# A two-layer local-attention block around full attention on eight cores: all eight PSUM banks, no filler matmuls, token-shifted projections, new queue orders

### What does this kernel compute?

```python
# x: (16, 256, 128) f32
def ffn(x):                              # two layers
    for l in range(2):
        h = shift_token(x)               # channels 64..127 come from the token before
        q, k, v = split(h @ wqkv[l], 3)  # 8 heads of 64
        q, k = l2norm(q) * q_scale[l], l2norm(k) * k_scale[l]
        q, k = rotary_xpos(q, k)
        x = x + local_attention(q, k, v) @ wo[l]     # windows of 64 and the window before
        h = layernorm(shift_token(x)) * ln_g[l] + ln_b[l]
        a, g = split(h @ w1[l] + b1[l], 2)           # 341 each
        x = x + (a * gelu(g)) @ w2[l] + b2[l]
    return x
x = x + 0.5 * ffn(layernorm(x))
x = x + full_attention(layernorm(x))     # 16 heads of 8, causal, biases
x = x + 0.5 * ffn(layernorm(x))
```

### What was edited?

Biases and norm parameters are loaded as rows and turned by one transpose (`COLS`) instead of by many loads of single columns. The k and v weights of layer 0 are loaded from ScalarE's queue. The output projections (`WO`, `W2`) write the shifted layout: channels 0 to 63 and 64 to 127 are separate matmuls with token columns one apart, and VectorE adds 128 rows at once. `W2`'s bias is a row of its weights. The last `W2` of each local block gives token rows and adds the state by identity matmuls, and the step `XADD` is gone. `WO` may begin with the first token tile, `W2` with the first hidden chunk, `V` with half of its turned probabilities. The order of the three matmuls of a split is new. `hidden` has two buffers, `o_t` its own, `parts` 6 instead of 8. The fillers are gone and their bank is used. All lists are written anew, and stream 1 goes first. The core of the diff:

```diff
-POOL_BANKS = BANKS - 1
 UNITS_KEPT = 4
 TURNED_KEPT = 3
-ROPES = 8
+ROPES = 6
+SUMS_KEPT = 16
...
-STATE.0.0.0.0.0 STATE.1.0.0.0.1 Q.0.0.1.0.2 Q.0.0.3.0.3 Q.0.0.0.0.4 Q.0.0.2.0.5 VAL.0.0.0.0.6 VAL.0.0.1.0.0
...
+STATE.0.0.0.0.0 STATE.1.0.0.0.1 COLS.0.0.0.0.1 Q.1.0.1.0.0 Q.1.0.0.0.2 Q.0.0.1.0.3 Q.1.0.3.0.1 VAL.0.0.0.0.4
...
+def low_weights_of(step, part):
+
+    kind, _, ph, n = step
+    if part == 0 and kind in ("Q", "VAL"):
+        x = "v" if kind == "VAL" else QKV[n % 2]
+        return made((f"{x}_lo", QKV_LAYER[PHASES[ph][1]]))
+    if part == 0 and kind == "W1":
+        return made(("w1_lo", DENSE_LAYER[PHASES[ph][1]]))
+    if part == 0 and kind in ("QF", "VALF"):
+        return made(("wf_lo", 0))
     return []
+
...
-        gelu = hidden = sb("hidden", [P, HC, T])
+        hidden = sb("hidden", [P, HIDDEN, HC, T + 2])
...
-        zeros = sb("zeros", [P, 512], BF16)
-        unread = psum("unread")
...
+                elif group == "rows":
+                    sp.wait_ge(rows_cleared, 1)
+                    pieces = a["L0_ffn_b1"].rearrange("l (h q) -> (l h) q", h=2)
+                    for n in range(HC):
+                        sp.dma_start(rows[n:2 * 2 * HC:HC, 0:HID_ROWS[n]], pieces[:, P * n:P * n + HID_ROWS[n]]).then_inc(rows_loaded, 16)
+                    for x, src in (("g", a["L0_ffn_ln_g"]), ("b", a["L0_ffn_ln_b"]),
+                                   ("v", a["L0_attn_bv"].rearrange("(o c) -> o c", o=1))):
+                        at = ROWS[x]
+                        sp.dma_start(rows[at:at + src.shape[0]], src).then_inc(rows_loaded, 16)
+                    for x in "qk":
+                        dst = rows[ROWS[x]:ROWS[x] + CHUNKS].rearrange("c (j b d) -> c j b d", b=PAD_D // FULL_D, d=FULL_D)
+                        src = a[f"L0_attn_b{x}"].rearrange("(j c d) -> c j d", c=CHUNKS, d=FULL_D)
+                        for b in range(len(PARTS)):
+                            sp.dma_start(dst[:, :, b], src).then_inc(rows_loaded, 16)
                 elif group == "w1":
...
-            def add_to_state(s, bank, dst, bias):
-                for rows, at in ((slice(0, HALF), 0), (slice(HALF, C), 1)):
-                    old = state[s][rows, at:at + T]
-                    new = dst[rows, :] if dst is not None else old
-                    if bias is None:
-                        last = nc.vector.tensor_tensor(new, bank[rows, 0:T], old, ALU.add)
-                    else:
-                        last = nc.vector.scalar_tensor_tensor(out=new, in0=bank[rows, 0:T], scalar=bias[rows], in1=old,
-                                                              op0=ALU.add, op1=ALU.add)
-                last.then_inc(sems["state_ready"], 1)
-
             def dense(step, part):
...
+                    before = ROPE_BEFORE[step]
+                    if before is not None:
+                        dve.wait_ge(sems["bank_filled"], count("bank_filled", ("R",) + before[1:]))
...
-                    if kind == "WO":
-                        add_to_state(s, bank, None, None)
+                    if kind == "WO" or kind == "W2" and not is_last(step):
+                        nc.vector.tensor_tensor(state[s][:], bank[:, 0:T + 1], state[s][:], ALU.add).then_inc(sems["state_ready"], 1)
...
-                    if kind == "XADD":
+                    if kind == "W2" and is_last(step):
...
+            for m in (1, 2):
+                cols = slice(INNER * m, INNER * (m + 1))
+                act.dma_start(raw_qkv[:, 0, cols], a["L0_ffn_wqkv"][0, :, cols]).then_inc(entry_loaded[m], 16)
+            for m, name in enumerate(("L0_ffn_q_scale", "L0_ffn_k_scale")):
+                src = a[name].rearrange("(o l) d -> o (l d)", o=1).to_broadcast([P, LAYERS * LOCAL_D])
+                act.dma_start(qk_scale[:, m].rearrange("p l d -> p (l d)"), src).then_inc(scales_loaded, 16)
...
 
-            def split_matmul(dst, hi, lo, w_hi, w_lo, moving_weights):
-                for n, (h, w) in enumerate(((hi, w_hi), (lo, w_hi), (hi, w_lo))):
+            def split_matmul(dst, hi, lo, w_hi, w_lo, moving_weights, low_waits):
+
+                for n, (h, w) in enumerate(((hi, w_hi), (hi, w_lo), (lo, w_hi))):
+                    for name, reached in low_waits[n]:
+                        pe.wait_ge(sems[name], reached)
...
+            def moved(half, first, end):
+
+                if half:
+                    at = slice(first + 1 if first else 0, end + 1)
+                    return at, at
+                at = slice(first, T + 1 if end == T else end)
+                return at, slice(at.start + 1, at.stop + 1)
...
-                    for h in range(LOCAL_HEADS):
+                    for h in (*blocks_of(0), *blocks_of(1)):
+                        if h == 1:
+                            pe.wait_ge(sems["turned_copied"], count("turned_copied", second))
...
-                    for c in range(CHUNKS):
-                        last = nc.tensor.matmul(bank[:, 0:T], w[:, c], o[:, c], start=(c == 0), stop=(c == CHUNKS - 1))
+                    for t in range(TILES):
+                        if t:
+                            pe.wait_ge(sems["heads_copied"], later("heads_copied", [("V", s, ph - 1, k) for k in range(TILES)]))
+                        for c in range(CHUNKS):
+                            for half in range(2):
+                                out, at, cols = slice(HALF * half, HALF * (half + 1)), *moved(half, P * t, P * (t + 1))
+                                last = nc.tensor.matmul(bank[out, at], w[:, c, out], o[:, c, cols], start=(t == 0 and c == 0),
+                                                        stop=(c == CHUNKS - 1), skip_group_check=True)
...
+                    l, gated, last_layer = DENSE_LAYER[what], hidden[:, HIDDEN_OF[s, ph]], is_last(step)
+                    if last_layer:
+                        for t in range(TILES):
+                            for half in range(2):
+                                out = slice(HALF * half, HALF * (half + 1))
+                                nc.tensor.matmul(bank[:, P * t + HALF * half:P * t + HALF * (half + 1)],
+                                                 state[s][:, P * t + half:P * (t + 1) + half], ident[:, out],
+                                                 start=(t == 0 and half == 0), stop=False, skip_group_check=True)
+                    for c, part in enumerate(HID_ROWS):
+                        k = part + (c == HC - 1)
+                        pe.wait_ge(sems["hidden_ready"], count("hidden_ready", ("W1", s, ph, c)))
+                        for n_ in range(2):
+                            if last_layer:
+                                last = nc.tensor.matmul(bank[:, P * n_:P * (n_ + 1)], gated[0:k, c, 1 + P * n_:1 + P * (n_ + 1)],
+                                                        w2[0:k, l, c], start=False, stop=(c == HC - 1), skip_group_check=True)
+                            else:
+                                out, at, cols = slice(HALF * n_, HALF * (n_ + 1)), *moved(n_, 0, T)
+                                last = nc.tensor.matmul(bank[out, at], w2[0:k, l, c, out], gated[0:k, c, cols],
+                                                        start=(c == 0), stop=(c == HC - 1), skip_group_check=True)
                 if kind in ("Q", "VAL"):
                     l = QKV_LAYER[what]
                     t, m = (n // 2, n % 2) if kind == "Q" else (n, 2)
...
-                for _ in range(WARMING.get((step, part), 0)):
-                    nc.tensor.matmul(unread[:], zeros[:, 0:P], zeros[:], start=True, stop=True)
```

More of the change, by code:

```diff
@@ L64 @@
 PLAIN = 2
+HIDDEN = 2
 INVERSES = 4
@@ L276 @@
 SCALED_ON_DVE = {x[1:] for x, part, _ in DVE_TEXT if x[0] == "Q" and part == SCALING}
+PREPARED_ON_DVE = {x[3] for x, _, _ in DVE_TEXT if x[0] == "READY"}
 def parts_on(step):
@@ L282, in parts_on @@
     if kind == "READY":
[L283 to L287, removed]
-        return (ACTE if what.endswith("_hi") or what == "w1_scaled" else DVE,)
+        what = PIECES[n][0]
+        if what.endswith("_hi") or what == "w1_scaled":
+            return (ACTE,)
+        return (DVE if n in PREPARED_ON_DVE else POOL,)
     if kind == "X":
@@ L390, in weights_of @@
             return made((name + "_hi", m))
+        if what in ("w1_scaled", "wf_scaled"):
+            return [("COLS", 0, 0, 0)]
         if half == "hi" and name not in QKV:
@@ L441 @@
 PE_ORDER, ACT_ORDER, DVE_ORDER, POOL_ORDER = ORDERS = [
-    [(x, part) for x, part, _ in text if x[0] not in ("WARM", "TABLE")] for text in (PE_TEXT, ACT_TEXT, DVE_TEXT, POOL_TEXT)]
+    [(x, part) for x, part, _ in text if x[0] != "TABLE"] for text in (PE_TEXT, ACT_TEXT, DVE_TEXT, POOL_TEXT)]
 def turns(order, takes, of, n):
@@ L501 @@
 SERVED = [x for x, _, _ in parsed(SP_TEXT)]
-WARMING = ahead(PE_TEXT, "WARM")
 PRELOADS = {x: {1: "Exp", 2: "Gelu"}[n] for x, n in ahead(ACT_TEXT, "TABLE").items()}
@@ L613, with first_needed @@
 TOTAL, NTH = tally((PE_ORDER, ACT_ORDER, DVE_ORDER, POOL_ORDER))
-def first_needed(order):
```

(131 more changed lines are left out.)

377 lines of the change are left out of this document (169 added, 208 removed).

### What did one profiled run look like?

One profiled execution on the slowest core, in us unless ns is written; L12 is line 12 of the kernel. 1 busy time (PEld: TensorE's weight loads), 2 busy tenths in 40 slices (PEclk: granted clock), 3 DMA queues, 4 the chain that ended last, 5 costly groups with the idle time before them and its releaser, 6 DMA issues.

```text
span 274.2 us, 6501 instructions; the slowest of 8 cores (269.9 to 274.2 us)
## 1 busy us (share of the span) xinstructions
PE 223.0 (81%) x2360; PEld 171.6 (63%) x2360; DVE 209.5 (76%) x452; ACT 176.4 (64%) x523; POOL 132.3 (48%) x155
## 2 busy tenths in 40 slices
PE   0685889999779888696999997789996897988692
PEld 0453678776567767574845655567785665777581
DVE  6699795669999765698878549899665999966532
ACT  2536699944789895250774594499972669986420
POOL 2799964676879561302000119879011699911100
PEclk9997799999999999997799999799999999999959
DMA  6444342000101000000000000010200010100001
GB/s 104 107 135 95 115 107 64 2 0 11 44 6 42 2 23 0 0 2 0 4 0 2 4 0 2 19 41 1 60 2 1 0 39 22 42 22 2 0 0 38
DMA packets 10683, 7.96 MB, mean 29 GB/s; under 512 B 4722, under 2 KB 8348, under 8 KB 10652
## 3 DMA queue, kind: packets, MB, share of 16 engines
q1 hardware_dynamic: 10652, 7.55, 11.7%
HBM read 4.14 MB, written 0.26 MB: 16 GB/s over the span
## 4 chain that ended last, share of the span: by engine, by line
PE 34%; DVE 23%; issue 13%; ACT 12%; POOL 9%; SPq 5%; DMA 3%; POOLq 0%; ACTq 0%; DVEq 0%
ACT probs L1086 7%; PE bank L1477 6%; DVE parts L1384 5%; POOL sums L952 4%; PE bank L1682 4%; PE bank L1524 3%; PE bank L1614 3%; PE bank L1701 3%; SPq L879 3%; DMA raw_qkv<-in_L_ffn_wqkv_dram 3%; PE bank L1542 2%; POOL parts L965 2%; PE bank L1509 2%; DVE sums L1392 2%; DVE parts L1402 2%
## 5 line engine op out<-in xcount | busy, mean ns | idle before, releaser
L944 POOL TENSOR_TENSOR rstd<-rstd,neg_half 128x2 f32<-128x2 f32 x14 | 10.4, 743 | 99.8 <-DVE rstd L1332 99.7
L952 POOL TENSOR_TENSOR sums<-sums,neg_half 128x8 f32<-128x8 f32 x32 | 53.7, 1678 | 2.7
L1086 ACT ACTIVATE probs<-bank,neg_max 128x128 f32<-128x128 f32 x128 | 45.4, 402 | 0.7 <-DVE neg_max L1268 0.6
L1384 DVE TENSOR_TENSOR parts<-bank,rope 128x1024 f32<-128x1024 f32 x32 | 38.5, 1215 | 0.0
L1086 ACT ACTIVATION_READ_ACCUMULATOR probs<-bank,neg_max 128x1 f32 x128 | 30.9, 242 | 0.0
L1477 PE MATMUL bank<-wqkv_hi,h_hi 128*128 128x512 f32 x48 | 22.6, 470 | 8.0 <-DVE h_lo L1373 6.0
L1268 DVE TENSOR_REDUCE neg_max<-bank 128x4 f32<-128x512 f32 x32 | 21.4, 686 | 8.2 <-PE bank L1542 8.2
L1701 PE MATMUL bank<-ident,parts 128*128 128x128 f32 x128 | 19.8, 290 | 9.3 <-POOL parts L965 3.8
L1152 ACT ACTIVATE squares<-bank 128x512 f32<-128x512 f32 x32 | 19.2, 611 | 7.3 <-PE bank L1477 6.9
L1701 PEld LDWEIGHTS bank<-ident,parts 128*128 128x128 f32 x128 | 14.8, 147 | 14.2 <-issue 8.7
L1392 DVE TENSOR_REDUCE sums<-squares 128x8 f32<-128x512 f32 x32 | 21.4, 678 | 2.8 <-ACT squares L1152 2.8
(11 more groups left out here) (160 smaller groups left out, 613.6 us busy)
## 6 DMA issues: line engine op xcount, KB each, us to landing
between<-val SPq DMA_DIRECT2D x24, 128.0 KB, 2.3
raw_qkv<-in_L_ffn_wqkv_dram SPq DMA_DIRECT2D x3, 256.0 KB, 7.5
raw_qkv<-in_L_ffn_wqkv_dram SPq DMA_DIRECT2D x1, 768.0 KB, 7.0
raw_w<-in_L_ffn_w_dram SPq DMA_DIRECT2D x2, 341.0 KB, 3.7
wo<-in_L_ffn_wo_dram SPq DMA_DIRECT2D x2, 256.0 KB
x_sb<-in_L_attn_x_dram SPq DMA_DIRECT2D x2, 128.0 KB, 3.4
rope<-in_rope_dram SPq DMA_DIRECT2D x1, 256.0 KB, 7.7
w<-in_L_ffn_w_dram SPq DMA_DIRECT2D x2, 128.0 KB
```

The lines of the kernel that those rows point to most:

```text
L952: nc.gpsimd.tensor_tensor(sums[:, u], sums[:, u], neg_half[:], ALU.pow).then_inc(sems["norms_ready"], 1)
L1086: last = nc.scalar.activation(probs[:, u, row], bank[:, P * n:P * (n + 1)], ACT.Exp, bias=neg_max[:, u, row:row + 1], accum_out=prob_sum[: ...
L1384: nc.vector.tensor_tensor(parts[:, u].rearrange("p o (h d) -> p o h d", d=LOCAL_D), bank[:].rearrange("p (o h d) -> p o h d", o=1, d=LOCAL ...
```

### How long did it take before?

| what | value |
|---|---|
| times of three runs | 277.85, 289.66, 289.48 us (median 289.48) |
| the profiled execution, span of its slowest core | 274.2 us (cores 269.9 to 274.2) |
| TensorE matmul busy | 223.0 us, 81%, 2360 matmuls |
| VectorE busy | 209.5 us, 76% |
| ScalarE busy | 176.4 us, 64% |
| GpSimd busy | 132.3 us, 48% |
| chain that ended last | TensorE 34%, VectorE 23%, issue 13%, ScalarE 12%, GpSimd 9%, SyncE's queue 5%, DMA 3% |

### What was expected?

TensorE was taken to bound most stages (81% busy), idling at handovers to VectorE and ScalarE. Terms for start, middle, end, fillers and order summed to about 9 us, 277.85 to some 269; 271 us was named, range 264 to 283.

### Did it help?

Change in run time: +1.6%.

The changed kernel takes 281.77 us (median of 4 runs, 281.42 to 282.06). Its ratio to the kernel before is 1.0164 (95% interval 1.010 to 1.0229): slower, though the interval reaches to both sides of 2%. Measured again on another chip the changed kernel took 281.8 us, ratio 1.0151 (1.0126 to 1.0176): slower by less than 2%. Some executions fall into a slower state of the chip, and the ratios and the medians from here on rest on undisturbed ones alone: of the kernel before one of four in the first measurement (277.85 us; the others took 289.2 to 289.7 us) and eight of 14 in the second (median 277.8 us).

What follows compares the result with a forecast made beforehand.

Steps and rivals of the forecast that it cites:

- the new order and the eighth bank: Queue orders and PSUM banks of the whole kernel: claimed they may give 1 to 2 us.
- The clock: Fillers left out: 1 us of TensorE gained, up to 2 us lost if the clock falls more often in full attention.
- The start: ScalarE's 9.2 us of waits for entry weights: two loads from its own queue and fewer ahead take 1.5 us off.
- The end: Chain behind the last hidden chunk: no second additions or transposes, two of three chunks multiplied early, 2 to 3 us less.
- The middle: State additions in every dense phase lose one of two instructions, the low half's 6.0 us idle halves: 4 us counted.
- Half-width matmuls: Split projections: double the matmuls at half the width, taken as even.
- the rival: Half-width WO and W2 take twice their time (about 20 us more TensorE), clock falls: about 284 us; over 2% slower 0.09.

### Why was the prediction wrong?

The forecast was 271 us, 7 us below the 277.8 of before; measured were 281.8 us, 4.0 us above it.

**The main cause: the new queue orders and banks cost more than everything else gains.** The changed code, put under the old orders and banks, took 276.0 us without fillers (ratio to before 0.9891, 0.9793 to 0.9989); with the new ones it takes 281.8 us (1.0151, 1.0126 to 1.0176). The two kernels differ in their lists alone: the orders of the engines, loads and stores, and the PSUM banks. That is 5.8 us by the times, though they come from two chips, or 2.6%, some 7 us, by the ratios. The prediction had said that the new order and the eighth bank may give 1 to 2 us; this step failed in its sign, and it was the one without a row behind it. Order and bank were not separated by a run.

The account, by times: 277.8 before; the code -4.0 (273.8 us, old orders and fillers kept); the fillers left out +2.2 (276.0); the new orders and banks +5.8 (281.8). By the ratios to before on the same chip it is -4.9, +1.9 and +7.2; the first of them is the least certain, as its interval reaches from no gain to 10 us.

**Where the orders lose.** The traces of all eight cores say it in TensorE's own time (us). Each figure is the median of the eight cores, so that a row need not add up. "At 1.2 GHz" is how long the granted clock was at the lower of its two levels, 1.2 and 2.4 GHz, between the first matmul and the last.

| kernel | first matmul | idle behind it | busy | at 1.2 GHz | last matmul ends |
|---|---|---|---|---|---|
| before | 7.0 | 40.2 | 221.9 | 20.5 | 269.2 |
| before, fillers left out | 7.4 | 41.9 | 223.6 | 34.1 | 272.5 |
| changed code, old orders, fillers kept | 10.0 | 31.3 | 224.0 | 13.7 | 266.2 |
| changed code, old orders, no fillers | 10.5 | 34.2 | 223.5 | 22.2 | 268.8 |
| changed kernel | 13.5 | 33.9 | 226.7 | 34.1 | 274.1 |
| changed kernel, masks behind the norms | 9.6 | 35.7 | 228.7 | 37.6 | 273.7 |
| changed kernel, 18 fillers again | 13.9 | 34.0 | 226.8 | 20.5 | 275.4 |

Between the fourth row and the fifth only the lists differ. TensorE is not idle for longer behind its first matmul. It starts 3.0 us later, and it is busy 3.2 us longer with the same matmuls, as 12 us more of its time are at the lower clock. That this is the clock's doing is not shown by a run of its own; it is read from the cores of the changed kernel: the one with 17 us at the lower level was busy 220.2 us, the one with 41 us 229.6.

The late start has a cause that a run shows in part: GpSimd builds the local masks ahead of the first norms. With that one step moved behind the norms the first transposes came at 9.6 us instead of 13.5, and the kernel took 280.05 us, 1.8 us less. The rest of the loss stayed: against the old orders TensorE then began 0.9 us earlier and idled 1.5 us more, and was busy 5.2 us longer, with 37.6 us at the lower clock instead of 22.2.

Why the new orders get the lower clock for longer stays open. They bring both streams into the full attention 6 us apart instead of 14, the first one 6.5 us later than the same code does under the old orders. Both streams together then take 65.7 us in it instead of 60.5, and the stretch behind it gives back 6.6 us (91.8 against 98.4). Whether the entry close together does it or the order inside the stage, no run separates.

**The clock.** The prediction took 1 us gained from the missing fillers and up to 2 us lost if the clock falls more often in the full attention. Taking them out of the kernel before cost some 2.2 us (280.05 against 277.8), and out of the changed code under the old orders 2.2 us (276.0 against 273.8), with the clock from 122 to 168 us at 0.78 (0.78 to 0.85 in the changed code) instead of 0.93. So the loss was real, and the gain didn't show. Fillers aren't the remedy for the new orders: with 18 of them again in the changed kernel TensorE's time at the lower level fell to that of before (20.5 us), but the fillers took 7.4 us themselves, its busy time stayed as it was, and the kernel took 286.2 us.

**The start.** I had taken 1.5 us off for loads from ScalarE's queue. With the old orders and the new loads the first transposes began at 10.0 us, 3.0 us later than before. The `x` tiles, issued at 0.7 us as before, took 4.9 us to land instead of 3.4 on the slowest cores, and 5.0 instead of 2.9 in the median of all: more weights, from the second queue, were under way on the DMA engines at the same time, which is the likeliest reason; no run took them away alone. The step that failed is that a load issued earlier makes the start earlier; what TensorE waits for first is `x` and its norm.

**The end.** I had taken 2 to 3 us. From the end of VectorE's work on the last hidden chunk to the end of the span it was 6.2 us before, 4.0 in the changed kernel and 4.2 with the new code and old orders, on every core: 2.0 to 2.2 us less. This term held, at its lower end.

**The middle.** One instruction for each addition to the state holds: 128 rows by 257 take 0.426 us, as much as each of the two of 64 rows by 256 took (0.423 us). VectorE has 9.7 us less work. TensorE's wait ahead of a split projection fell from 8.0 to 3.2 us. I had counted 4 us for all this, and under the old orders it is there: TensorE's idle time behind its first matmul fell from 40.2 to 31.3 us with fillers and from 41.9 to 34.2 without. The part that VectorE ended fell by 10 us (26.8 to 16.3, and 28.4 to 18.3), the parts of ScalarE and GpSimd grew by 0.1 to 1.8 us each. By stages it is 2.4 us ahead of the first stream's `W2` of phase 4, 1.6 to 2.4 in the full attention and 3.5 to 4.1 behind it, the end included. The first of these is no clear gain: with the masks moved TensorE began 3.9 us earlier and idled 2.1 us more in that same stretch, so a late start is partly made up there. Without it and the end the middle is left with some 3 to 4.5 us, an estimate from these numbers. My terms for start, middle and end came to 8 us and the code's whole gain is 4.0 to 4.9; the start is what was wrong in them.

**Half-width matmuls.** The forecast took them as even, and the rival as double. They are even: one `WO` is now 32 matmuls of half width in 1.98 us, and was 8 of full width in 1.89 to 1.99 us. The Trainium skill, "TensorE: Matmul & The Clock Gate", section "Why this matters for your kernels", states that matmuls with few output rows run side by side when their outputs lie in separate groups of PSUM partitions. The trace agrees: the two of a pair begin 5 to 12 ns apart, and the next pair about 110 ns later.

### What carries over to other kernels?

A new static order is a change of its own: put the new code under the old order before you judge either, because a gain of 4 us in the code can lie hidden under a loss of 6 us in the order. Judge an order by where TensorE's time goes on all cores, into idle time, busy time and time at the lower clock, and not by the slowest core's busy share, which hardly differed here (228.4 and 229.6 us). A stage of one stream that grows by 14 us isn't a loss of 14 us when the other stream has moved into it. In a hand-written queue, constant work such as masks goes behind the first thing that all other engines wait for; here that gave 1.8 us.

### What did the runs show that I had not expected?

- TensorE can be wholly busy and still run at half clock. With the old orders and no fillers the slowest core was busy for the whole 13.60 us from 141.0 to 154.6 us, as far as the modelled ends of matmuls can tell, at the lower level throughout; the kernel before, with its fillers of 128 x 128, was busy 13.47 us there at the higher level. The windows of the two (us, then busy time and count of TensorE, its loads, VectorE, ScalarE, GpSimd, then clock, DMA share, GB/s):

```profile
141.00:154.60 13.60, 13.60 (x132) 7.09 (x124) 8.53 (x20) 4.34 (x9) 0.00 (x0) 0.50 0.01 1
```

```profile
141.00:154.60 13.60, 13.47 (x176) 8.09 (x174) 10.66 (x30) 6.04 (x15) 0.00 (x0) 1.00 0.01 1
```

  Most matmuls of that stretch are narrow, of 32 or 64 rows or 32 columns. Ahead of the fall TensorE had paused three times, for 0.35, 0.53 and 0.36 us, between 135.7 and 139.3 us. The Trainium skill, "TensorE: Matmul & The Clock Gate", section "A second HAM failure mode: psum-queue depth-cycling", puts the swings of another kernel down to short idle times between groups of matmuls. The three pauses agree with that for the fall, but in the 13.6 us at half clock there were none; no run here tells what kept the clock down.
- A higher clock didn't mean a faster kernel: the changed kernel with fillers had a mean clock of 0.934 to 0.973 on its cores, above the 0.927 to 0.969 without, and took 286.2 us, as the fillers' own 7.4 us of TensorE used up what the clock gave back.
- Cores under the same program and the same load differ by 7.3 us in the changed kernel (272.0 to 279.3 us) and by 4.3 us in the one before. In the changed kernel all begin their first matmul at 13.5 us and idle 32.6 to 35.7 us behind it, and what differs is the busy time, 220.2 to 229.6 us. The core with the highest clock (core 6, 0.969) ended first, the one with the lowest (core 4, 0.927) last.
